# Every tile's output weighted by slot on its way out of PSUM, and one filler matmul in place of four ahead of the first pick

### What does this kernel compute?

```python
logits = einsum('td,ed->te', xt, Wr)              # xt = layernorm(x1)
k_scores, k_ids = top_k(softmax(logits), 2)
k_w = k_scores / (k_scores.sum(-1) + eps)
combine = sum(one_hot(k_ids, 8) * k_w[..., None], 1)
h = relu(einsum('td,efd->etf', xt, Wg)) * einsum('td,efd->etf', xt, Wu)
out_e = einsum('etf,edf->etd', h, Wd)
out = x1 + einsum('te,etd->td', combine, out_e)
```

### Which lines change?

All 23 tiles get slot weights, so the weight split and its matmuls widen from 3 to 23 columns of tiles. Tiles 9 to 22 are weighted by ScalarE as they are copied from PSUM. Tiles 0 to 8 (`PLAIN`), which are copied ahead of the weights, are weighted in SBUF by ScalarE after the copies of tiles 9 to 13, and their stores wait for that. At the end VectorE adds `x1`, first and second choices without weights. Ahead of the first pick one filler runs instead of four.

```diff
+PLAIN = 9
-WARM = (2, 3, 2, 4)
+WARM = (2, 3, 2, 1)
...
-        weight_part = sb("weight_part", [P, KB, PARTS, LATE], BF16)
-        slot_weight = sb("slot_weight", [P, LATE])
+        weight_part = sb("weight_part", [P, KB, PARTS, NT], BF16)
+        slot_weight = sb("slot_weight", [P, NT])
...
             for j in range(NT - LATE):
                 pool.wait_ge(y_ready, j + 1)
+                if j < PLAIN:
+                    pool.wait_ge(plain_weighed, j + 1)
                 nc.gpsimd.indirect_dma_start(
                     out=y_d, out_offset=bass.IndirectOffsetOnAxis(ap=put_at[:, j:j + 1], axis=0),
...
-            for at in range(LATE - 1):
+            for at in range(LATE):
                 low_part(at)
-            pool.wait_ge(first_half, 1)
-            pool.wait_ge(second_ready, 1)
-            nc.gpsimd.tensor_tensor(y_back[:, 0, seqs(0), :], y_first[:, seqs(0), :], y_second[:, seqs(0), :], ALU.add
-                                    ).then_inc(sum_ready, 1)
-            low_part(LATE - 1)
...
             def copy_y(j):
 
                 act.wait_ge(y_done, j + 1)
+                if j < PLAIN:
+                    nc.scalar.activation(y_sb[:, j, :], ps_out[1][:, 0:D], ACT.Copy).then_inc(y_ready, 1)
+                    return
+                act.wait_ge(slot_weight_ready, 1)
                 if j < NT - LATE:
-                    nc.scalar.activation(y_sb[:, j, :], ps_out[1][:, 0:D], ACT.Copy).then_inc(y_ready, 1)
+                    nc.scalar.activation(y_sb[:, j, :], ps_out[1][:, 0:D], ACT.Copy, scale=slot_weight[:, j:j + 1]
+                                         ).then_inc(y_ready, 1)
...
-            for j in range(NT - 1):
-                relu(j + 1)
-                copy_y(j)
-            weigh_second(0)
-            copy_y(NT - 1)
-            weigh_second(1)
+            def weigh_plain(j):
+
+                act.wait_ge(slot_weight_ready, 1)
+                act.wait_ge(y_ready, j + 1)
+                nc.scalar.activation(y_sb[:, j, :], y_sb[:, j, :], ACT.Copy, scale=slot_weight[:, j:j + 1]
+                                     ).then_inc(plain_weighed, 1)
+
+            for j in range(NT):
+                if j + 1 < NT:
+                    relu(j + 1)
                 copy_y(j)
+                if PLAIN <= j < PLAIN + (PLAIN + 1) // 2:
+                    for i in range(2 * (j - PLAIN), min(2 * (j - PLAIN) + 2, PLAIN)):
+                        weigh_plain(i)
...
                 chain(nc.vector.tensor_tensor(
-                    late_weight[:], in_tile[:, :, late],
-                    weight[:].rearrange("p k (b a) -> p (k b) a", a=1).to_broadcast([P, KB, LATE]), ALU.mult))
-                chain(nc.vector.tensor_copy(weight_part[:, :, 0, :], late_weight[:]))
+                    choice_weight[:], in_tile[:],
+                    weight[:].rearrange("p k (b a) -> p (k b) a", a=1).to_broadcast([P, KB, NT]), ALU.mult))
+                chain(nc.vector.tensor_copy(weight_part[:, :, 0, :], choice_weight[:]))
...
-            def weigh_first(h):
+            def add_rows(h):
 
                 dve.wait_ge(y_in[h], 16)
-                for b in range(h * HB, (h + 1) * HB):
-                    last = nc.vector.scalar_tensor_tensor(y_first[:, b, :], y_back[:, 0, b, :], weight[:, 0, b:b + 1],
-                                                          x1[:, b, :], ALU.mult, ALU.add)
-                last.then_inc(first_half, 1)
+                chain(nc.vector.tensor_tensor(y_first[:, seqs(h), :], y_back[:, 0, seqs(h), :], x1[:, seqs(h), :],
+                                              ALU.add))
+                chain(nc.vector.tensor_tensor(y_back[:, 0, seqs(h), :], y_first[:, seqs(h), :],
+                                              y_back[:, 1, seqs(h), :], ALU.add))
...
-            weigh_first(0)
+            add_rows(0)
             take_top(LATE - 1)
-            weigh_first(1)
-            dve.wait_ge(first_half, 2)
-            dve.wait_ge(second_ready, 2)
-            dve.wait_ge(sum_ready, 1)
-            nc.vector.tensor_tensor(y_back[:, 0, seqs(1), :], y_first[:, seqs(1), :], y_second[:, seqs(1), :], ALU.add
-                                    ).then_inc(sum_ready, 1)
+            add_rows(1)
             for i in range(4):
                 add_late(i)
...
                 for q in range(KB):
-                    last = nc.tensor.matmul(ps_x[0][:, 0:PARTS * LATE], in_row[:, q, :],
+                    last = nc.tensor.matmul(ps_x[0][:, 0:PARTS * NT], in_row[:, q, :],
```

More of the change, by code:

```diff
@@ L168, in build @@
         y_first = x_h
-        y_second = xr
         o_sb = x_sb
@@ L178, in build @@
         y_rest = sb("y_rest", [P, LATE, D])
-        late_weight = sb("late_weight", [P, KB, LATE])
-        rest1 = sb("rest1", [P, KB, LATE])
-        rest2 = sb("rest2", [P, KB, LATE])
-        weight_part = sb("weight_part", [P, KB, PARTS, LATE], BF16)
-        slot_weight = sb("slot_weight", [P, LATE])
+        choice_weight = sb("choice_weight", [P, KB, NT])
+        rest1 = sb("rest1", [P, KB, NT])
+        rest2 = sb("rest2", [P, KB, NT])
+        weight_part = sb("weight_part", [P, KB, PARTS, NT], BF16)
+        slot_weight = sb("slot_weight", [P, NT])
         desc = con[:, C_DESC:C_DESC + E].rearrange("p (a e) -> p a e", a=1).to_broadcast([P, B, E])
@@ L276, in build @@
         low_ready = sem("low_ready")
-        first_half = sem("first_half")
-        sum_ready = sem("sum_ready")
-        second_ready = sem("second_ready")
+        plain_weighed = sem("plain_weighed")
         out_ready = sem("out_ready")
@@ L518, in copy_y @@
                 act.wait_ge(y_done, j + 1)
+                if j < PLAIN:
+                    nc.scalar.activation(y_sb[:, j, :], ps_out[1][:, 0:D], ACT.Copy).then_inc(y_ready, 1)
+                    return
+                act.wait_ge(slot_weight_ready, 1)
                 if j < NT - LATE:
-                    nc.scalar.activation(y_sb[:, j, :], ps_out[1][:, 0:D], ACT.Copy).then_inc(y_ready, 1)
+                    nc.scalar.activation(y_sb[:, j, :], ps_out[1][:, 0:D], ACT.Copy, scale=slot_weight[:, j:j + 1]
+                                         ).then_inc(y_ready, 1)
                 else:
                     at = j - (NT - LATE)
-                    act.wait_ge(slot_weight_ready, 1)
                     nc.scalar.activation(y_part[:, at, 0, :], ps_out[1][:, 0:D], ACT.Copy,
-                                         scale=slot_weight[:, at:at + 1]).then_inc(top_ready, 1)
+                                         scale=slot_weight[:, j:j + 1]).then_inc(top_ready, 1)
                     act.wait_ge(rest_ready, at + 1)
                     nc.scalar.activation(y_part[:, at, 1, :], y_rest[:, at, :], ACT.Copy).then_inc(mid_ready, 1)
-            def weigh_second(h):
-                act.wait_ge(weight_ready, 1)
-                act.wait_ge(y_in[h], 16)
-                for b in range(h * HB, (h + 1) * HB):
-                    last = nc.scalar.activation(y_second[:, b, :], y_back[:, 1, b, :], ACT.Copy,
-                                                scale=weight[:, 1, b:b + 1])
-                last.then_inc(second_ready, 1)
-            for j in range(NT - 1):
-                relu(j + 1)
+            def weigh_plain(j):
[6 more added lines that the diff above has]
+                    relu(j + 1)
                 copy_y(j)
-            weigh_second(0)
-            copy_y(NT - 1)
-            weigh_second(1)
+                if PLAIN <= j < PLAIN + (PLAIN + 1) // 2:
+                    for i in range(2 * (j - PLAIN), min(2 * (j - PLAIN) + 2, PLAIN)):
+                        weigh_plain(i)
             ov = out.rearrange("s (b d) -> s b d", b=B)
@@ L760, in split_weights @@
             def split_weights():
-                late = slice(NT - LATE, NT)
                 dve.wait_ge(in_tile_ready, 1)
@@ L766, in split_weights @@
                 chain(nc.vector.tensor_tensor(
-                    late_weight[:], in_tile[:, :, late],
-                    weight[:].rearrange("p k (b a) -> p (k b) a", a=1).to_broadcast([P, KB, LATE]), ALU.mult))
-                chain(nc.vector.tensor_copy(weight_part[:, :, 0, :], late_weight[:]))
-                chain(nc.vector.tensor_tensor(rest1[:], late_weight[:], weight_part[:, :, 0, :], ALU.subtract))
+                    choice_weight[:], in_tile[:],
+                    weight[:].rearrange("p k (b a) -> p (k b) a", a=1).to_broadcast([P, KB, NT]), ALU.mult))
+                chain(nc.vector.tensor_copy(weight_part[:, :, 0, :], choice_weight[:]))
+                chain(nc.vector.tensor_tensor(rest1[:], choice_weight[:], weight_part[:, :, 0, :], ALU.subtract))
                 chain(nc.vector.tensor_copy(weight_part[:, :, 1, :], rest1[:]))
@@ L794, in take_top @@
                 dve.wait_ge(slot_weight_ready, 1)
-                nc.vector.scalar_tensor_tensor(y_rest[:, at, :], ps_out[1][:, 0:D], slot_weight[:, at:at + 1],
```

(14 more changed lines are left out.)

### What did one profiled run look like?

How to read it: one execution, slowest core, us unless ns; L and a number is a source line. 1 busy time by engine, 2 the same in 40 slices (tenths; PEclk the granted TensorE clock), 3 DMA queues, 4 the chain that set the end, 5 groups by cost and what they waited for, 6 DMA issues and landing times.

```text
span 106.6 us, 2536 instructions
## 1 busy us (share of the span) xinstructions
PE 94.3 (88%) x842; PEld 89.0 (83%) x842; DVE 57.8 (54%) x180; ACT 42.0 (39%) x122; POOL 60.2 (56%) x75
## 2 busy tenths in 40 slices
PE   0448999989899879999999999999999999999750
PEld 0428897847799769999999999999999999999650
DVE  5677859979795213377733455532222222344891
ACT  3168642249974204332213332233333333343820
POOL 7647940184060777777777777777777333321510
PEclk9999999855899999999999999999999999999998
DMA  2891999913505354899998779987777761009105
GB/s 66 246 359 36 289 424 393 426 51 106 118 2 195 69 208 114 212 317 389 269 324 332 214 152 207 370 264 241 233 222 228 220 218 43 22 22 349 45 0 197
DMA packets 7941, 21.84 MB, mean 205 GB/s; under 512 B 1542, under 2 KB 2442, under 8 KB 7801
## 3 DMA queue, kind: packets, MB, share of 16 engines
q1 hardware_dynamic: 6009, 18.72, 50.7%
q0 software_dynamic: 1344, 2.50, 10.9%
q10 hardware_dynamic: 576, 0.46, 1.4%
HBM read 18.53 MB, written 3.41 MB: 206 GB/s over the span
## 4 chain that ended last, share of the span: by engine, by line
PE 60%; DMA 14%; DVE 9%; POOL 5%; ACT 4%; issue 4%; DVEq 0%; ACTq 0%; POOLq 0%
PE ps_g L993 17%; PE ps_u L1002 17%; PE ps_out L1018 15%; DMA decay<-decays 5%; PE ps_x L976 4%; DMA y_back<-y_d 3%; DMA tok<-tok_d,get_at 3%; PE ps_u L920 3%; PE ps_out L980 2%; DMA y_d<-y_sb,put_at 2%; ACT xr L534 2%; POOL ctx_rms L384 2%; POOL rstd L392 2%; DVE x_h L618 2%; DVE stats L563 2%
## 5 line engine op out<-in xcount | busy, mean ns | idle before, releaser
L425 POOL DMA_INDIRECT y_d<-y_sb,put_at x20 | 20.1, 1004 | 11.9 <-ACT y_sb L520 7.3
L418 POOL DMA_INDIRECT tok<-tok_d,get_at x21 | 21.2, 1008 | 9.4 <-issue 5.8
L993 PE MATMUL ps_g<-tok_t,w_ring 128*128 128x128 f32 x184 | 24.6, 276 | 0.8 <-DVE tok_t L669 0.8
L1018 PE MATMUL ps_out<-wd_all,hid_t 128*128 (+1 forms) x184 | 24.4, 276 | 0.5 <-ACT y_sb L520 0.5
L669 DVE COPY tok_t<-ps_out 128x128 f32<-128x128 f32 x21 | 6.1, 292 | 33.7 <-PE ps_out L980 33.7
L1002 PE MATMUL ps_u<-tok_t,w_ring 128*128 128x128 f32 x184 | 24.3, 275 | 0.0
L993 PEld LDWEIGHTS ps_g<-tok_t,w_ring 128*128 128x128 f32 x184 | 22.4, 192 | 1.3 <-DVE tok_t L669 1.1
L1018 PEld LDWEIGHTS ps_out<-wd_all,hid_t 128*128 128x128 f32 x184 | 22.4, 192 | 0.6 <-DVE hid_t L746 0.6
L1002 PEld LDWEIGHTS ps_u<-tok_t,w_ring 128*128 128x128 f32 x184 | 22.4, 192 | 0.0
L499 ACT ACTIVATE relu_g<-ps_g 128x512 f32<-128x512 f32 x23 | 13.7, 596 | 17.8 <-PE ps_g L993 17.8
L746 DVE TENSOR_TENSOR hid_t<-relu_g,ps_u 128x512 f32<-128x512 f32 x23 | 15.6, 679 | 2.9 <-PE ps_u L1002 2.9
(11 more groups left out here) (153 smaller groups left out, 119.1 us busy)
## 6 DMA issues: line engine op xcount, KB each, us to landing
w_ring<-w_gate_up SPq DMA_DIRECT2D x23, 512.0 KB, 4.8
wd_all<-w_down SPq DMA_DIRECT2D x1, 2048.0 KB, 7.8
ctx_sb<-ctx_rows SPq DMA_DIRECT2D x2, 512.0 KB, 5.7
y_d<-zeros SPq DMA_DIRECT2D x4, 256.0 KB, 5.6
y_back<-y_d SPq DMA_DIRECT2D x2, 512.0 KB, 4.0
x_sb<-x_rows SPq DMA_DIRECT2D x2, 256.0 KB, 6.7
tok_d<-xr SPq DMA_DIRECT2D x2, 256.0 KB, 3.2
tok<-tok_d,get_at POOLq DMA_INDIRECT x21, 5.4
```

The lines of the kernel that those rows point to most:

```text
L418: nc.gpsimd.indirect_dma_start(out=tok[:, j, :], out_offset=None, in_=tok_d, in_offset=bass.IndirectOffsetOnAxis(ap=get_at[:, j:j + 1], ax ...
L425: nc.gpsimd.indirect_dma_start(out=y_d, out_offset=bass.IndirectOffsetOnAxis(ap=put_at[:, j:j + 1], axis=0), in_=y_sb[:, j, :], in_offset= ...
L993: last = nc.tensor.matmul(ps_g[j % 2][:, c * P:(c + 1) * P], w_ring[:, j % RING, c * P:(c + 1) * P], tok_t[:, j % 3, :], start=True, stop= ...
L1018: last = nc.tensor.matmul(ps_out[1][:, 0:D], hid_t[:, j % 2, c * P:(c + 1) * P], wd[:, c * D:(c + 1) * D], start=(c == 0), stop=(c == FC - 1))
```

### How long did it take before?

| what | value |
|---|---|
| time, median of 3 runs (lowest, highest) | 108.83 us (108.09, 109.18) |
| the profiled execution: time, span | 108.37 us, 106.6 us |
| busy in the span: TensorE, VectorE, ScalarE, GpSimd | 94.3, 57.8, 42.0, 60.2 us |
| chain that ended last: TensorE, DMA, VectorE, GpSimd, ScalarE | 60%, 14%, 9%, 5%, 4% |
| granted TensorE clock over the span | 0.965 of full speed |

### Faster or slower?

Run time went up by 1.1%.

| | before | after |
|---|---|---|
| median of 20 runs each (lowest, highest) | 109.09 us (107.54, 111.98) | 109.22 us (108.28, 110.40) |
| ratio after to before, 95% interval | | 1.0114 [1.0086, 1.0142] |
| profiled execution: time, span | 108.37, 106.6 us | 108.44, 106.7 us |
| matrix for the first pick begun, to slot numbers out of PSUM | 24.31 to 33.20: 8.89 us | 23.60 to 33.15: 9.55 us |
| transpose of tile 2 to the slot-weight matmuls, by the chain | 38.03 to 53.82: 15.79 us | 37.96 to 54.41: 16.45 us |

By the ratio the kernel became about 1.1% slower. The ratio compares only the runs that no disturbance made longer, while the medians cover all runs and differ by 0.1%. The two spans are alike only because the profiled execution after came to its routing 0.71 us earlier (the pick matrix was begun at 23.60 against 24.31 us), in a part that the change doesn't touch.

The account below looks back on a forecast made before the run. TensorE was taken to bound the kernel from first tile to last. 108.83 less 0.5 (routing), plus 1.0 (middle), less 1.0 (tail), plus 0.1 (scaled copy) gave about 108.4 us, range 107.5 to 109.5.

Parts of the forecast that it names:

- scaled copy: Return of the tiles: ScalarE's copy from PSUM, now with the weight as scale, costs 0.1 us.
- Fillers: Routing, ahead of the first tile: one filler instead of four ends the picks at 28.05, not 28.55 us: 0.5 gained.
- the half clock through the picks and the first gate matmuls: Routing: missing fillers leave the clock at 1.2 GHz that long, ending about 109.7 us; chance of slower 0.17.
- Split: Middle: six wider VectorE operations grow some 1.65 us; token copy at 52.40, not 51.18; gate matmuls about 1.0 us late.
- Tail: End: last tile's split no longer queues behind weighing; final adds start about 101.9, not 102.93: 1.0 us gained.
- Stores: Return of the tiles: nine deferred weighings hold the first stores back some 2 us; they catch up before the last.

### Why was the prediction wrong: the picks started earlier and ended later?

The forecast was 108.4 us against 108.83, a ratio of 0.996, from three terms: 0.5 us gained ahead of the first tile, 1.0 us lost in the middle, 1.0 us gained at the end (less 0.1 for a scaled copy). Measured was a ratio of 1.0114 [1.0086, 1.0142]: slower, not slightly faster. The main cause is that taking out three fillers, forecast as a gain of 0.5 us, lost time: done alone in the old kernel it made it 1.0074 [1.0037, 1.0112] times as long, about 0.8 us. The loss in the middle was real and forecast (0.78 us of 1.0), and the end gave back less (0.67 us of 1.0). Between the sum forecast (0.4 us faster) and the pieces seen in the two traces (0.77 us slower) lie 1.17 us. The stretch of the fillers alone, 0.66 us longer instead of 0.5 shorter, accounts for 1.16; the other misses cancel.

**Fillers: the step that failed, by its sign.** The forecast let the first eight picks start about 1 us earlier at the half clock and ended all of them at 28.05 us. That end comes out only if the full clock returns where the old trace had it, at 27.5 us, whatever the fillers do; the sum put the effect of the fillers on the clock at nothing. The picks did start earlier: 0.73 us after the start of the pick matrix instead of 1.47. But without the fillers the clock came back only at 29.3 us, the picks took 3.78 us instead of 2.77, and the slot numbers came 0.66 us later from the same starting point. Putting three fillers back took the changed kernel from 1.0114 to 1.0043 [1.0002, 1.0085], again about 0.8 us, give or take 0.5. The forecast named the half clock through the picks and the first gate matmuls as its way to end slower, at 109.7 us, and gave slower by over 1% a chance of only 0.17.

What the fillers change, as far as the runs show, is how often the clock returns early. Two kernels that differ by three fillers alone (the changed one with its split cut in two) had the clock fall at 22.2 us with one filler and at 22.4 with four; it returned at 29.0 us with one and at 25.8 with four. Over all runs on record the higher mean clock that goes with such a short stretch, 0.978 to 0.984, occurs in 15 of 53 runs with four fillers and in none of 38 with one. Whether four fillers also gain in the other runs isn't settled: the old kernel's 23 such runs have a median of 108.78 us, and with one filler its 12 runs have 108.62. So the 0.8 us need not be a saving in every execution, and its size stays uncertain. The traces of the old and the changed kernel alone would not have settled it: the half clock lasted 6.8 us in both and fell 3.6 us ahead of the pick matrix in one, 1.1 us ahead in the other.

The Trainium skill, in "TensorE: Matmul & The Clock Gate", section "What's actually happening", says that the throttled clock is the default state and that activity releases it. The matched pair agrees: from 23 to 24 us TensorE was busy for 0.74 us with one filler, and idle again for 0.33 us ahead of the picks, while with four it had no gap, and the release came 3.2 us later with one. It isn't the whole account: in the old kernel's trace TensorE had no gap from 22.5 us on either, and the full clock returned only at 27.5 us.

**Split: right mechanism, somewhat too large.** The forecast was that the wider split would delay the next tile's token copy, and TensorE with it. Six VectorE operations over 368 values a partition in place of 48 took 2.98 us in place of 1.56 (forecast: 1.65 more, measured 1.42), and the next tile's token copy waited behind them. One tile takes 2.79 us, so the copy was due at 51.10 us, 2.79 after the one at 48.31; it came at 52.02, 0.92 us late where 1.22 was forecast, and TensorE was held for 0.66 us where 1.0 was forecast. The matmuls that gather the slot weights, 69 columns wide instead of 9, added 0.12 us that the forecast left out. With the six operations shared between two tiles the hold went from the trace; with four fillers in place the same edit took the ratio from 1.0043 [1.0002, 1.0085] to 0.9979 [0.9945, 1.0014]. That speaks against the hold being made up later; with one filler the same edit's run was too uncertain to tell (1.0103 [1.0037, 1.0168]).

**Tail: right mechanism, too large.** The forecast let the final adds start 1.0 us earlier, since the last tile's split no longer queues behind weighing. They came 0.67 us sooner after the second-last tile's copy. All four traces with the new ending show 5.23 to 5.24 us for that stretch, while the two with the old one show 5.90 and 5.60, so the gain is 0.4 to 0.7 us. The chain changed hands: VectorE's adds no longer end last; the last tile's three-way split does, which runs over four engines in turn, and behind it TensorE's matmuls. VectorE sat idle for 0.53 us waiting for them. The split's own VectorE step still stood behind the two adds of the first half, at 100.66 us, 0.25 us after its data were ready.

**Stores: right that they catch up.** Held back until the weights were there, GpSimd's first store came at 65.94 us instead of 61.97, and GpSimd stood idle for 3.56 us ahead of it where some 2 us were forecast. The stores then ran nearly back to back, most of them 1.3 us apart, and were level by the last: issued 0.77 us after its copy in both kernels.

```profile
61.97 1.02 POOL L425 DMA_INDIRECT y_d<-y_sb,put_at  x1 [0.30 <-issue]
```

After:

```profile
65.94 1.03 POOL L425 DMA_INDIRECT y_d<-y_sb,put_at  x1 [3.56 <-ACT y_sb L533]
```

The scaled copy took 0.09 us longer, off the path that set the end.

The pieces seen in the two traces add up to +0.77 us, or 0.7%, and the routing's share of it depends on where the clock fell in those two executions; the runs say 0.9% to 1.4%. A tail gain nearer 0.4 us would close most of that. The tail wasn't measured by itself, so some 0.2 to 0.8 us stay open, as does whether tail and cut split together beat the old kernel: 0.9979 [0.9945, 1.0014].

### What carries over to other kernels?

A matmul whose result nobody reads can still pay: before removing a filler, read the granted clock behind it, over several executions and not from one trace, and price the work that follows at both levels. Small VectorE work tucked between two steps of a TensorE-bound loop is free only up to the idle time ahead of the next step; here VectorE had 0.42 us idle and its copy 0.29 us to spare, and the widening took 1.42. When a chain's last link is made shorter, look for the link just behind it: it caps the gain.

### What did the runs show of the hardware?

ScalarE's copy of 128x128 from PSUM took 367 ns with a scale for each partition read from memory and 276 ns without. The two groups after, by line (count, busy us, mean ns of one, idle time before them):

```profile
L519 ACT ACTIVATE y_sb<-ps_out,slot_weight 128x128 f32<-128x128 f32 x11 | 4.0, 367 | 14.3 <-PE ps_out L1010 13.0
L515 ACT ACTIVATE y_sb<-ps_out 128x128 f32<-128x128 f32 x9 | 2.5, 276 | 10.9 <-PE ps_out L1010 10.9
```

The Trainium skill, in "ScalarE: Activation LUTs", section "What ACT_TABLE_LOAD costs", gives about 93 ns for each such operand; the 91 ns here agree.

Sixteen matmuls of 128x128 took 1.95 us as one group at the full clock (the second tile's picks, begun at 30.77 us) and 3.78 us at the half clock (the first tile's), both in the trace after.

How long TensorE stays at the half clock is not a property of the kernel alone: executions of the kernel before show mean granted clocks of 0.979 to 0.982 in 6 of 29 runs and of 0.953 to 0.968 in the others.
